# A gated cross-attention block: one subtraction in four of the probabilities' lower halves moves from VectorE to GpSimd

**Profile.** How to read it: one execution, slowest core, us unless ns; L and a number is a source line. 1 busy time by engine, 2 the same in 40 slices (tenths; PEclk the granted TensorE clock), 3 DMA queues, 4 the chain that set the end, 5 groups by cost and what they waited for, 6 DMA issues and landing times.

```text
span 753.7 us, 13391 instructions
## 1 busy us (share of the span) xinstructions
PE 621.8 (82%) x4492; PEld 357.5 (47%) x4492; DVE 615.0 (82%) x1105; ACT 370.4 (49%) x484; POOL 326.4 (43%) x340
## 2 busy tenths in 40 slices
PE   2543387898989898766999999999999369999996
PEld 2432263455555554553555555555545135554553
DVE  1989897699999998987888887888785778888882
ACT  1655488899999998763232213121321124343331
POOL 7877503455555554452311211121110157777751
PEclk9655599999999999998999999999999769999999
DMA  6972811222222222282300000000000001111122
GB/s 243 371 313 77 299 38 29 59 72 78 69 78 68 78 69 59 66 243 93 113 1 0 0 0 0 0 0 0 1 29 1 0 0 57 57 57 56 57 71 70
DMA packets 36344, 55.99 MB, mean 74 GB/s; under 512 B 6368, under 2 KB 20704, under 8 KB 36304
## 3 DMA queue, kind: packets, MB, share of 16 engines
q1 hardware_dynamic: 31648, 37.19, 15.7%
q0 software_dynamic: 4656, 18.29, 6.9%
HBM read 30.94 MB, written 18.22 MB: 65 GB/s over the span
## 4 chain that ended last, share of the span: by engine, by line
PE 38%; DVE 29%; issue 12%; ACT 8%; POOL 5%; DMA 5%; SPq 2%; DVEq 1%; POOLq 0%; ACTq 0%
PE PS L1012 20%; PE PS L1082 9%; DVE H L1519 4%; DVE mixed L1493 3%; POOL H L563 2%; ACT H L1211 2%; DVE XG L1835 2%; SPq L439 2%; DVE XG L1836 2%; PE PS L1069 1%; DMA H<-h_blk 1%; DVE w_gu L1442 1%; PE PS L822 1%; PE PS L797 1%; ACT PS L1342 1%
## 5 line engine op out<-in xcount | busy, mean ns | idle before, releaser
L1012 PE MATMUL PS<-w_gu,mixed 128*128 128x464 f16 (+1 forms) x1152 | 229.7, 359 | 4.7 <-DVE mixed L1720 2.6
L1012 PEld LDWEIGHTS PS<-w_gu,mixed 128*128 128x128 f16 x1152 | 112.1, 98 | 113.6 <-issue 8.0
L1082 PE MATMUL PS<-w_down,qa_all 128*128 128x512 f16 (+1 forms) x352 | 106.1, 383 | 3.6 <-DVE mixed L1875 2.5
L588 POOL TENSOR_TENSOR H<-H 128x1024 f16<-128x1024 f32 x32 | 75.7, 2365 | 61.3 <-ACT H L1217 57.4
L1493 DVE TENSOR_REDUCE mixed<-PS 128x2 f32<-128x1024 f32 x64 | 77.9, 1218 | 12.4 <-PE PS L822 7.5
L638 POOL TENSOR_TENSOR qa_all<-qa_all,a_blk 128x512 f32<-128x512 f32 x15 | 15.9, 1057 | 144.4 <-DVE qa_all L1641 144.4
L1297 ACT ACTIVATE mixed<-PS,sc 128x464 f32<-128x464 f32 (+1 forms) x48 | 30.6, 638 | 86.4 <-PE PS L1012 86.4
L1211 ACT ACTIVATE H<-PS 128x1024 f32<-128x1024 f32 x64 | 65.7, 1027 | 14.4 <-PE PS L847 13.6
L1217 ACT CAST H<-H 128x1024 f16<-128x1024 f32 x64 | 67.1, 1048 | 1.5
L1082 PE MATMUL PS<-w_down,mixed 128*128 128x512 f16 (+1 forms) x176 | 67.4, 383 | 0.0
L866 PEld LDWEIGHTS PS<-mixed,H 128*128 128x128 f16 x1536 | 53.1, 98 | 27.6 <-issue 23.5
(11 more groups left out here) (215 smaller groups left out, 1180.3 us busy)
## 6 DMA issues: line engine op xcount, KB each, us to landing
H<-h_blk SPq DMA_DIRECT2D x192, 32.0 KB, 1.9
wt_scratch<-H SPq DMA_DIRECT2D x10, 512.0 KB, 9.2
H<-in_x SPq DMA_DIRECT2D x16, 256.0 KB
qa_all<-in_ctx_in SPq DMA_DIRECT2D x16, 256.0 KB, 2.7
x_scratch<-H SPq DMA_DIRECT2D x16, 256.0 KB, 2.0
xt_scratch<-H SPq DMA_DIRECT2D x16, 256.0 KB, 3.6
xg<-x_scratch SPq DMA_DIRECT2D x16, 256.0 KB, 2.7
out_y<-xg SPq DMA_DIRECT2D x16, 256.0 KB, 2.0
```

The lines of the kernel that those rows point to most:

```text
L588: nc.gpsimd.tensor_tensor(p_lo[slot], p32[half], p_hi[slot], ALU.subtract).then_inc(p_lower_ready[half], 1)
L1012: last = nc.tensor.matmul(PS[:, 2 * w + slot, 0:w_n], a[u][:, jt * P:(jt + 1) * P], b[:, cc:cc + w_n], start=(k == 0), stop=(k == 3 * NT - 1))
L1082: last = nc.tensor.matmul(PS[:, 6 + u, :], a[u][0:r, it * P:(it + 1) * P], b[0:r, it * N:(it + 1) * N], start=(it == 0 and k == 0), stop=( ...
```

**Timings so far.**

| | before |
|---|---|
| median of the runs | 750.38 us |
| the profiled execution's own time | 755.53 us |
| its span | 753.7 us |
| PE busy | 621.8 us, 82% |
| VectorE (DVE) busy | 615.0 us, 82% |
| ScalarE (ACT) busy | 370.4 us, 49% |
| GpSimd (POOL) busy | 326.4 us, 43% |
| GpSimd's subtraction, line 588, x32 | 75.7 us, mean 2365 ns |
| VectorE's subtraction, line 1519, x32 | 39.7 us, mean 1242 ns |
| busy in 200 to 250 us: PE, DVE, ACT, POOL | 44.94, 47.30, 47.02, 29.27 us |

**Task.**

```python
def attn(Q, K, V, ...):                      # Q = layernorm(x), K = V = ctx; 32 batches of (64, 512)
    q = einsum('oc,bcn->bon', Wq, Q) + bq    # 32 channels
    k = einsum('oc,bcn->bon', Wk, K) + bk
    v = einsum('oc,bcn->bon', Wv, V) + bv    # 64 channels
    attention = softmax(einsum('bcn,bcm->bnm', q, k), axis=-1)       # 512 x 512 per batch
    return gamma * einsum('bcm,bnm->bcn', v, attention) + V
x = x + tanh(g_xattn) * attn(...)
x = x + tanh(g_ffn) * ffn(layernorm(x))      # quantised gate/up (2 x 1376 columns), silu, quantised down
```

**Modification.** The second lower half of the batches with odd `n` is subtracted by GpSimd. GpSimd's program does it at the start of the step after, ahead of that step's first half; the last one stands after the loop over the passes, ahead of the second gather. VectorE keeps the second halves of the batches with even `n`.

```diff
@@ GpSimd's program
             def attention_pass(ii, ahead):
+                first = isinstance(ii, int) and ii == 0
                 for n in range(4):
+                    if n % 2 == 0 and not (first and n == 0):
+                        p_lower(*((ii, n - 1) if n else (ii - 1, 3)), 1)
                     p_lower(ii, n, 0)
                     i2b, n2 = (ii, n + 2) if n < 2 else (ii + 1, n - 2)
                     if n < 2 or ahead >= 1:
@@
             passes_ahead(pool, attention_pass)
 
+            p_lower(PAIRS - 1, 3, 1)
             gather_group(1)
@@ VectorE's program
-                    if not (first and n == 0):
-                        p_lower(*((ii, n - 1) if n else (ii - 1, 3)), 1)
+                    if n % 2 == 1:
+                        p_lower(ii, n - 1, 1)
                     if not (first and n < 2):
                         batch_out(m2b, nm2)
@@
             passes_ahead(dve, attention_pass)
-            p_lower(PAIRS - 1, 3, 1)
             batch_out(PAIRS - 1, 2)
```

**Forecast.** ScalarE and VectorE were both taken to limit the steady attention passes. To 750.4 us the forecast added 4 us for the steady rounds and 5.5 us for the end of attention, 759.9 us; it predicted 760 us, range 753.5 to 768 us.

**Effect.** The kernel now needs 1.2% more time.

With the change the kernel takes 760.12 us (median of four runs, 759.02 to 761.78), beside 750.91 us for the kernel before in all its four runs (749.84 to 753.34). The ratio is 1.0117, with a 95% interval from 1.009 to 1.0144: 9.2 us slower. The profiled execution took 761.78 us, its span is 759.9 us.

The account below looks back on a forecast made before the run.

Parts of the forecast that it names:

- the end of attention: Last batch: GpSimd's last subtraction stands behind the first gather's four indirect transfers, delaying VectorE's work; counted as 5.5 us.
- the steady passes: Steady attention rounds: about 0.3 us left over in each of some 14 rounds, 4 us in all.
- a start 5.9 us later: End of attention: VectorE's work on the last batch starts near 334.7 us, where it had begun at 328.79 us.
- the subtraction end at 333.7 us: End of attention: GpSimd's last subtraction, after the fourth transfer, ends near 333.7 us; VectorE had finished it at 326.94 us.
- the exponential of the second half slips by 0.6 us: Steady pass: the second half's next exponential waits for the moved subtraction, ending near 253.5 us, and slips about 0.6 us.
- only 0.31 us of idle time takes that up: Steady pass: only the 0.31 us that ScalarE idled before its next exponential absorbs the slip; about 0.3 us remains.
- the residual base could not come sooner: Steady pass: GpSimd's residual base, ending at 251.31 us, cannot come sooner, since it hangs on ScalarE's own sequence.
- queue behind the residual base: Steady pass: the moved subtraction waits behind the residual base on GpSimd, ending near 253.5 us and not at 252.40 us.
- the relief of VectorE removes ScalarE's idle half microsecond: Rival, all 16 rounds: ScalarE's idle half microsecond goes, 8 us, outweighing the end; about 748 us; chance of faster 0.05.

**Why the prediction was right, and where it was right by a wrong sum.**

The prediction was 760 us: 5.5 us for the end of attention and 4 us for the steady passes. The kernel took 760.12 us, 9.2 us more than before.

**The main cause is the very last subtraction.** GpSimd runs in order, and the change puts this one behind the four indirect transfers of the first gather. Given to GpSimd alone, with all else as before, it made the kernel take 758.5 us, 6.7 us over the kernel before (4.2 to 9.2 us); put back on VectorE in the changed kernel, it gave back 4.7 of 9.2 us. TensorE waited 5.71 us for it. From ScalarE's last exponential of attention to the maximum over the activations it took 13.34 us in the kernel before (13.40 us in a second profile), 18.84 us in the changed kernel and 18.86 us with this subtraction alone moved: 5.5 us more, and from there to the end of the span the changed kernel lost nothing further. The prediction had worked out a start 5.9 us later and put down 5.5 us, without saying why less. Counted from the last exponential, the work on the last batch started 5.8 us later, and some of the 0.56 us that VectorE had idled for the gather took up the rest. So the mechanism held, and in the trace the size was met.

The absolute times were met partly by luck. The prediction had the subtraction end at 333.7 us and the last batch's work on VectorE start at 334.7 us; the trace has 333.68 us and 335.34 us. But the changed kernel reached its last exponential 0.79 us later than the profile that the prediction was made from, and its first indirect transfer took 0.98 us where that profile had 1.79 us. The two cancel, and the fourth transfer ends at about 331.5 us in both.

**The steady passes were mis-sized.** The prediction said that the exponential of the second half slips by 0.6 us, that only 0.31 us of idle time takes that up, and that 0.3 us are left in each of 14 rounds. The wait came as described: ScalarE idles 0.36 us per tile for GpSimd. But the period went only from 12.55 to 12.60 us, 0.05 us and not 0.3 us. Both terms were off. From the exponential whose lower part moved to the next exponential of a second half, which needs its buffer, it took 6.13 us in the kernel before (246.90 to 253.03 us) and 6.60 us in the changed kernel (246.16 to 252.76 us), a slip of 0.47 us. And the distance from there to the following exponential shrank from 2.85 to 2.42 us, by 0.43 us, more than the idle time that the row showed. That the residual base could not come sooner was right: it began 3.14 us after that same exponential in both.

**The rest came from elsewhere, and its cause is open.** With fifteen of the subtractions on GpSimd and the last on VectorE the kernel took 755.5 us, 4.1 us over before, just the size that the prediction had put on the steady rounds. With only the twelve of the first six passes on GpSimd it took 752.5 us. So the three in the last two passes cost 2.9 us by the medians and 2.3 us by the ratios to the kernel before, and the twelve 1.4 to 2.2 us, of which the period explains 0.05 us x 11 = 0.6 us. The last two passes are written out and not looped. In them TensorE waits for the transfers of the stacked projections, and its granted clock, from 280 to 300 us, is 0.83 in the changed kernel, 0.91 in the first profile of the kernel before and 1.00 in the second. ScalarE's six batches there took 43.45, 42.27 and 39.87 us. So the changed kernel lost 1.2 us or 3.6 us in them, according to which profile of the kernel before it is held against, and the two profiles of one and the same kernel differ there by 2.4 us. Whether the change brings the slow clock about or only met it in its profile is open. The total is right and the division is not; 4 us on the steady rounds was the right number for a wrong place, and that is luck.

**The position behind the residual base was the right thing to look at.** The prediction saw that the moved subtraction would queue behind the residual base, which hangs on ScalarE's and VectorE's own sequence. With the same fifteen subtractions ahead of it the kernel took 750.8 us, 4.6 us less, and its period fell to 12.26 us. That is the other side of the forecast's rival, "the relief of VectorE removes ScalarE's idle half microsecond": it does so, by 0.3 us per tile, but only where GpSimd's result comes in time. In its profile, from ScalarE's copy of the row maxima of the 8th batch to that of the 26th, this gives 2.8 us against the second profile of the kernel before. Yet by the medians the kernel only drew level with the one before (0.5 us under it, interval from 2.1 us under to 0.6 us over). In its one profile the first eight batches took 50.26 us, beside 49.88 and 47.02 us in the two profiles of the kernel before; whether they ate up the gain is not shown.

**What to carry to other kernels.**

Work that moves to another engine moves to a place in that engine's order, and the price of the place can be far above the price of the work: here 2.1 us of subtraction cost 6.7 us once it stood behind four transfers of 1.25 us each. It pays to look at the first and the last instance apart from the steady ones, for that is where an in-order engine does other things. And where two pieces of work are both wanted at once, as the gather and the last subtraction were, changing their order on one engine trades one wait for the other: with the subtraction ahead of the gather the kernel still took 758.6 us, while with it on VectorE it took 755.5 us. Last, two profiles of one kernel can differ by more than the effect that is looked for: a loss is better counted between two marks within a trace than in times from its start.

**What the runs showed of the hardware.**

GpSimd's and VectorE's subtractions, which both read two operands from SBUF, hold each other up. Line 588's subtraction takes 2126 ns at the least in the kernel before and 2965 ns at the most; with the change, where VectorE no longer subtracts at the same time, the most is 2142 ns (instructions of the line, loop and ends: min/median/max; first the kernel before, then the changed one):

```profile
L588 POOL TENSOR_TENSOR H<-H x31: 2126/2135/2965, 130.1 to 323.7; 128x1024 f16<-128x1024 f32 x31
```
```profile
L588 POOL TENSOR_TENSOR H<-H x47: 2117/2132/2142, 129.3 to 331.5; 128x1024 f16<-128x1024 f32 x47
```

A long one in the kernel before (timeline of 240 to 262 us) starts at 251.58 us, while VectorE's subtraction runs from 251.16 to 252.40 us:

```profile
251.58 2.80 POOL L588 TENSOR_TENSOR H<-H 128x1024 f16<-128x1024 f32 x1 [0.27 <-ACT H L1217]
```

It ends at 254.38 us, 1.98 us after VectorE's end, which is close to one undisturbed subtraction of 2.13 us, as if it was held until VectorE was done. It goes the other way as well: VectorE's subtraction at 316.98 us took 1.57 us and not 1.21 us, when GpSimd's residual base had run since 316.20 us. The Trainium skill says so on its page SBUF — State Buffer, section "Who interferes with whom": a VectorE operation on two inputs in SBUF takes a read interface that it shares with GpSimd, and the one that issues second is blocked until the first is done. This case's traces agree with that within 0.15 us. So a part of what GpSimd took on it had already been paying: its mean fell from 2365 to 2131 ns, 0.23 us on each of the 32 that it did before.

TensorE's granted clock at one and the same place differs between executions of the same kernel: in the two profiles of the kernel before it was 0.50 in the one from 288 to 290 us and 1.00 in the other over 280 to 300 us, and their spans are 753.7 and 748.4 us. TensorE had waited 2.20 us for a transfer just before the fall in the one, and 0.32 us at this place in the other. A wait of 2.26 us further on in that second profile (before 296.68 us) was followed by no fall: the clock was 1.00 from 290 to 310 us.
